# First-batch projections into banks of their own, VectorE side work in short pieces, middle parts on GpSimd

## The chip, the cores and the metric

The kernel runs on one core of a Trainium2 chip. The time is what the device takes from start to end of one execution, in microseconds (us), as the median of several. TensorE (PE) does matmuls and transposes, VectorE (DVE), ScalarE (ACT) and GpSimd (POOL) the elementwise work, SyncE (SP) issues most DMAs; GpSimd issues the indirect ones. Each engine works through its own queue in order, and they meet at semaphores.

## The reference

A small language model tower over 8 sequences of 512 tokens with 128 features: 8 convolution layers, one differential attention block, one mixture-of-experts block. Cut to attention and routing:

```python
q1, k1 = heads(x @ Q1_w.T), heads(x @ K1_w.T + K1_b)      # 8 heads of 16; q2, k2 the same
v = heads(x @ V_w.T)
a1 = softmax(einsum(q1, k1) / scale); a2 = softmax(einsum(q2, k2) / scale)
lam = exp(lambda_q1 * lambda_k1) - exp(lambda_q2 * lambda_k2) + 0.2
o = einsum('bhqk,bhkd->bhqd', a1 - lam * a2, v)
xn = group_norm(o, 4 groups over features and positions) * gn_w + gn_b
h = h + xn @ out_w.T + out_b                              # x above is layernorm(h)
...
router_logits = layernorm(h) @ router_w.T + bias          # 64 experts
topk_p, topk_i = top_k(softmax(router_logits), 6)         # gates are normalised over the 6
slot = rank of the token within its expert; valid = slot < 768
h = h + shared experts + sum of the chosen experts' outputs times their gates
```

## The kernel before

Three blocks follow each other, each with its own buffers: `tower` (convolutions), `attention` and `experts`. The diff touches `attention` only. Batches 0 to 5 are sent to the experts by indirect DMA (144 in all, 24 per batch, from GpSimd, `scatter`); batches 6 and 7 are treated densely.

`attention` has a part for the first batch (`first`) and then a schedule written out by hand: steps (t, g) with t from 0 to 9 and g from 0 to 3, each with 16 units u. A place in it is written (g,u) here: (3,9) is unit 9 of round 3. Every engine walks through the same units and at each place does what its `if (g, u) == ...` lines say. Per unit TensorE computes one 128x512 block of scores for the row maxima (L848, into one of three banks `ps_m`), and VectorE reduces it (L1292). One round later the 16 maxima are turned, split into two bf16 rows (`split_rows`, L1257) and sent through DRAM into two extra rows of the stacks. Two rounds later the scores are computed again with the maxima taken off (L863, two banks `ps_e`), ScalarE takes the exponential (L1032), and TensorE multiplies with the values (`pv`, L835, in groups of four outputs, at units 6, 10, 14 and 2). Three rounds later the result is turned and normalised by `output` (L1267) at unit 10.

Beside that, in step t, lie the side chains of other batches:

- F, batch t+1: `take` and `tokens` bring the batch in, `stats` (L1235) its mean and variance, GpSimd's `norm` (L1096) the rsqrt, `ztok` and the residual H2. Then come four projections into the one bank `psC` (L798). Each result is split into three bf16 parts that add up to the float32: ScalarE writes the float32 `q32` and the high part (`split`, L984), GpSimd subtracts (`take_rest`, L1109), ScalarE rounds the rest to the middle part (`middle`, L997), GpSimd subtracts again (`low`, L1115). SyncE stores the parts to DRAM (`keep_parts`) and loads them back into the stacks in another layout (`load_stack`), from which both score matmuls read.
- T, batch t-1: group norm from (2,14) on. GpSimd computes its rsqrt in `rstd_of` (L1090) from `gvar`; VectorE waits for it at (3,9) (L1322) with `gsc`. Then xn, the output projection at (3,13), and at (3,14) h2c, its statistics and their aggregate `tmv` in one piece (L1334 to L1343). GpSimd makes the rsqrt and R from it.
- R, batch t-2: R is turned at (0,9), router logits at (0,11), then on VectorE the largest eight, the shifted probabilities, the mask M, the gates, the kept ranks Mv and the slots, in blocks at (0,11) to (0,14), (1,0) to (1,2) and (1,6). GpSimd scatters in pieces of 4, 6, 5, 4 and 5, between the splits and the rsqrts, in the order of its own queue.

In `first` the same chain runs for batch 0 with nothing beside it, each projection waiting for the copy of the one before out of `psC`. The last batch's chain runs after all rounds, as a drain, and the experts start when it is done.

## Time and profile before

| | us |
|---|---|
| median of 3 runs | 1405.42 (1405.13 to 1405.62) |
| the profiled execution | 1406.19 |
| its span, first to last instruction | 1404.4 |
| PE busy in it | 1263.6 (90%) |
| DVE busy | 998.1 (71%) |
| ACT busy | 726.6 (52%) |
| POOL busy | 755.1 (54%) |

The mean granted TensorE clock is 0.954 of 2.4 GHz. Matmul records are modelled at their ends and overlap, so a busy TensorE is not one at its limit. The profile's idle time is given per instruction with the engine that ended it; an average over the span mixes the three blocks, so the windows below cut attention out.

### The profile page before, as it was taken

What the parts mean: (1) busy time and instruction counts of PE and PEld (TensorE: products, weight loads), DVE (VectorE), ACT (ScalarE), POOL (GpSimd) and SP (SyncE); (2) the same over time, 40 slices, a digit from 0 to 9 for tenths busy, and PEclk for the clock granted to TensorE, in tenths of its full rate; (3) what the DMA queues carried; (4) which work ended last, traced back from release to release, by engine and by line L of the source; (5) the groups of instructions that cost most, each with busy time, mean ns of one, the idle gap of its engine ahead of it and who ended that gap; (6) DMA issues with size and microseconds to landing.
All of it is one profiled execution on the core that took longest, in us unless ns stands there. A gap on an engine that the chain in (4) does not pass through costs nothing. (4 is left out here: it accounts for less than half of the span.)

```text
span 1404.4 us, 26354 instructions
## 1 busy us (share of the span) xinstructions
PE 1263.6 (90%) x8116; PEld 759.7 (54%) x8116; DVE 998.1 (71%) x2231; ACT 726.6 (52%) x1458; POOL 755.1 (54%) x871
## 2 busy tenths in 40 slices
PE   5999999999847998988989898885799999999995
PEld 5999999999812333333333333232456656444442
DVE  6677777677617889898888787973477764677775
ACT  3555555555523777777767676673344444222221
POOL 2988888888634123767676756551000000577774
PEclk9999999999957999999999999997799999999997
DMA  7970000000043332516060505000688887567897
GB/s 200 406 302 1 0 0 0 0 0 0 2 112 74 88 96 54 143 41 160 22 150 30 135 29 128 12 9 1 214 288 293 282 281 262 165 187 182 195 168 96
DMA packets 98285, 168.79 MB, mean 120 GB/s; under 512 B 18607, under 2 KB 59958, under 8 KB 94998
## 3 DMA queue, kind: packets, MB, share of 16 engines
q1 hardware_dynamic: 88982, 152.17, 34.9%
q0 software_dynamic: 9216, 15.58, 7.0%
q8 instruction: 40, 0.66, 0.2%
q14 instruction: 47, 0.39, 0.1%
HBM read 95.97 MB, written 74.97 MB: 122 GB/s over the span
## 5 line engine op out<-in xcount | busy, mean ns | idle before, releaser
L1292 DVE TENSOR_REDUCE nm<-ps_m 128x1 f32<-128x512 f32 x512 | 328.0, 681 | 70.9 <-PE ps_m L848 68.5
L1032 ACT ACTIVATE ex<-ps_e 128x512 f32<-128x512 f32 x512 | 288.0, 597 | 114.9 <-PE ps_e L863 112.6
L1874 POOL DMA_INDIRECT got<-expert_out,idx x144 | 141.1, 980 | 259.4 <-DMA expert_out<-yt 215.8
L848 PE MATMUL ps_m<-stack 96*128 96x512 bf16 x512 | 200.4, 397 | 42.3 <-DVE nm L1292 30.0
L863 PE MATMUL ps_e<-stack 98*128 98x512 bf16 x512 | 196.2, 385 | 12.3 <-ACT ex L1032 9.7
L1159 POOL DMA_INDIRECT dispatched<-R,sidx x144 | 141.9, 986 | 56.5 <-issue 56.5
L184 POOL TENSOR_TENSOR z_tower<-y_tower,rstd 128x512 f32<-128x512 f32 x128 | 133.1, 1040 | 56.2 <-DVE rstd L467 52.1
L848 PEld LDWEIGHTS ps_m<-stack 96*128 96x128 bf16 x512 | 51.9, 102 | 194.2 <-DVE nm L1292 147.8
L835 PE MATMUL ps_o<-ex,Vx 128*32 128x512 f32 x1024 | 139.6, 617 | 4.2 <-ACT OT L1038 3.4
L350 ACT ACTIVATE sq<-y_tower 128x512 f32<-128x512 f32 x128 | 80.7, 631 | 106.3 <-DVE y_tower L455 106.3
L455 DVE TENSOR_TENSOR y_tower<-y,both 128x512 f32<-128x512 f32 x128 | 88.3, 690 | 61.4 <-PE y L281 56.9
L462 DVE TENSOR_REDUCE sumsq<-sq 128x4 f32<-128x512 f32 x128 | 87.7, 685 | 37.3 <-ACT sq L350 37.3
L1733 ACT ACTIVATE act_g<-pg 128x512 f32<-128x512 f32 x66 | 39.4, 597 | 132.5 <-PE pg L1651 132.5
L863 PEld LDWEIGHTS ps_e<-stack 98*128 98x128 bf16 x512 | 50.0, 98 | 83.2 <-ACT ex L1032 64.7
L234 PE MATMUL t<-ident_t,z_tower 128*128 128x128 f32 x544 | 81.6, 273 | 4.9 <-POOL z_tower L184 2.9
L1753 DVE TENSOR_TENSOR hid<-pu,act_g 128x384 f32<-128x384 f32 x64 | 35.5, 555 | 69.9 <-ACT act_g L1707 69.8
L1701 ACT ACTIVATE xT<-px 128x384 f32<-128x384 f32 x128 | 56.0, 488 | 56.1 <-PE px L1611 55.9
L272 PE MATMUL y<-conv_w,pair 128*128 (+1 forms) x512 | 78.1, 275 | 0.0
L1659 PE MATMUL py<-hid,wdn 128*128 128x512 f32 x128 | 66.5, 602 | 2.8 <-DVE hid L1824 2.8
L1596 PEld LDWEIGHTS py<-wdn,hid 64*128 64x128 f32 x768 | 47.9, 187 | 39.2 <-issue 39.2
L272 PEld LDWEIGHTS y<-conv_w,pair 128*128 128x128 f32 x512 | 67.3, 192 | 0.0
L234 PEld LDWEIGHTS t<-ident_t,z_tower 128*128 128x128 f32 x544 | 63.7, 142 | 6.0 <-POOL z_tower L184 3.6
(229 smaller groups left out, 2749.9 us busy)
## 6 DMA issues: line engine op xcount, KB each, us to landing
dispatched<-zrow SPq DMA_DIRECT2D x48, 512.0 KB, 5.6
rows<-dispatched SPq DMA_DIRECT2D x32, 768.0 KB, 5.2
expert_out<-yt SPq DMA_DIRECT2D x32, 768.0 KB, 3.8
gates_spread<-dense_gates SPq DMA_DIRECT2D x128, 128.0 KB, 3.5
parts_scratch<-parts SPq DMA_DIRECT2D x32, 384.0 KB, 2.5
stack<-parts_scratch SPq DMA_DIRECT2D x32, 384.0 KB, 7.0
stack<-parts_scratch SPq DMA_DIRECT2D x32, 256.0 KB, 5.9
wgu<-in_experts_gu SPq DMA_DIRECT2D x64, 128.0 KB, 2.1
```

What stands on the lines that cost most here:

```text
L184: pool.tensor_tensor(z[:, c % RING], y[:, c % RING], rstd[:, c % RING, :].unsqueeze(2).to_broadcast([P, QT, D]), ALU.mult).then_inc(z_read ...
L234: last = pe_.transpose(dst[:, q * P:(q + 1) * P], src[:, q, :], ident[:])
L272: last = pe_.matmul(mid[:, h, :], pair[:, s, h * P:(h + 1) * P], W[:, layer, n, 1, :], start=True, stop=True)
L455: dve.tensor_tensor(y[:, c % RING].rearrange("p (e h) d -> p e (h d)", e=2), ps_y[c % 2][:].rearrange("p (e h) d -> p e (h d)", e=2), both ...
L462: dve.tensor_reduce(sumsq[:, c % RING, :], sq[:, c % 2, :].rearrange("p (q d) -> p q d", q=QT), AX.X, ALU.add).then_inc(sumsq_ready, 1)
L835: last = pe.matmul(ps_o[32 * j:32 * j + 32, :], Vx[p][:, c, 2 * gg + j % 2, :], ex[:, 4 * (c % 2) + j, :], start=(c == 0), stop=(c == QT - 1))
L848: pe.matmul(ps_m[M_BANK[u]][:], stack[par][2 * mp_][0:KT, h, q * P:(q + 1) * P], stack[par][2 * mp_ + 1][0:KT, h, :], start=True, stop=Tru ...
L863: pe.matmul(ps_e[u % 2][:], stack[p][2 * m_ + 1][0:KM, h, c * P:(c + 1) * P], stack[p][2 * m_][0:KM, h, :], start=True, stop=True).then_in ...
L1032: act.activation(ex[:, 4 * (c % 2) + u % 4, :], ps_e[u % 2][:], ACT.Exp, scale=float(HD) ** -0.5).then_inc(exp_done, 1)
L1159: pool.indirect_dma_start(dram["rows_x"], bass.IndirectOffsetOnAxis(ap=sidx[:, q, k:k + 1], axis=0), R[par][:, q, :], None, bounds_check=E ...
L1292: dve.tensor_reduce(nm[:, g % 2, u:u + 1], ps_m[M_BANK[u]][:], AX.X, ALU.max, negate=True).then_inc(max_ready, 1)
L1874: pool.indirect_dma_start(got[m % NG][:, k, :], None, dram["rows_y"], bass.IndirectOffsetOnAxis(ap=idx[:, m, k:k + 1], axis=0)).then_inc(g ...
```

## The change

For the first batch, the four projections go into four different PSUM banks without waiting for each other; high, middle and rest parts get buffers of their own (some lent by `ex`, which is not in use yet). VectorE computes `ztok` and takes the rest straight from PSUM. The lambda exponentials of ScalarE move from the very start to behind the first values.

In the rounds, ScalarE's `middle` is gone: GpSimd's `lower_parts` computes rest, middle (by a subtraction with bf16 output) and low in one go; `q32` becomes two buffers. On GpSimd split 0 of round 1 stands ahead of the wait for the scatters. On VectorE `split_rows` is done in two pieces at units 3 and 4, `output` in three at units 10 to 12, `stats` in three at (0,5) to (0,7), the statistics of h2c at (3,15), (0,0) and (0,1), and the router's chain is spread over (0,12) to (2,0), with sums and gates behind Mv instead of ahead of it. ScalarE's exponential of `prob` moves from (0,13) to (1,1).

```diff
@@ sync, first
-                keep_parts(0, 0)
-                keep_parts(0, 1)
-                load_stack(0, 0, 0)
...
+                for j in range(4):
+                    sp.wait_ge(parts_ready, j + 1).then_inc(sp_passed, 1)
+                    sp.dma_start(dram["parts"][j].rearrange("a p t -> p a t"), first_parts[j]).then_inc(stored[j], 16)
+                    if j >= 1:
+                        load_stack(0, j - 1, 0)
                 load_stack(0, 3, 0)
@@ tensor, first
+                pe.wait_ge(zT_ready, 1)
                 for j in range(4):
-                    project(0, j)
-                values(0)
+                    pe.matmul(first_proj[j][:], wproj[:, j, :], zT[:], start=True, stop=True).then_inc(proj_done, 1)
...
@@ scalar
-            act.wait_ge(lam_ready, 1)
-            act.activation(lam[:, 0, :], lam[:, 1, :], ACT.Exp).then_inc(lam_ready, 1)
...
             def split(b, j):
...
-                act.activation(q32[:], psC[:], f, **bias)
+                act.activation(q32[:, j % 2], psC[:], f, **bias)
                 act.activation(parts[:, j % 2, PLACE[j % 2][0], :], psC[:], f, **bias).then_inc(hi_ready, 1)
-
-            def middle(b, j):
-                n = 4 * b + j
-                act.wait_ge(rest_ready, n + 1)
-                act.activation(parts[:, j % 2, PLACE[j % 2][1], :], rest[:], ACT.Copy).then_inc(mid_ready, 1)
...
+                for j in range(5):
+                    if j < 4:
+                        bias = {"bias": kbias[:, j:j + 1]} if j % 2 else {}
+                        act.wait_ge(proj_done, j + 1)
+                        act.activation(first_parts[j][:, PLACE[j % 2][0], :], first_proj[j][:],
+                                       ACT.Identity if j % 2 else ACT.Copy, **bias).then_inc(hi_ready, 1)
+                    if j >= 1:
+                        act.wait_ge(rest_ready, j)
+                        act.activation(first_parts[j - 1][:, PLACE[(j - 1) % 2][1], :], first_rest[j - 1], ACT.Copy
+                                       ).then_inc(mid_ready, 1)
@@ gpsimd
+            def lower_parts(b, j):
+                n = 4 * b + j
+                pool.wait_ge(hi_ready, n + 1).then_inc(pool_passed, 1)
+                pool.wait_ge(parts_ready, n).then_inc(pool_passed, 1)
+                hi = parts[:, j % 2, PLACE[j % 2][0], :]
+                pool.tensor_tensor(rest[:], q32[:, j % 2], hi, ALU.subtract).then_inc(rest_ready, 1)
+                pool.tensor_tensor(parts[:, j % 2, PLACE[j % 2][1], :], q32[:, j % 2], hi, ALU.subtract
+                                   ).then_inc(mid_ready, 1)
+                pool.wait_ge(mid_ready, n + 1).then_inc(pool_passed, 1)
+                pool.tensor_tensor(parts[:, j % 2, PLACE[j % 2][2], :], rest[:], parts[:, j % 2, PLACE[j % 2][1], :],
+                                   ALU.subtract).then_inc(parts_ready, 1)
...
                 if g == 1:
+                    if F:
+                        lower_parts(t + 1, 0)
                     if earlier and routed_to_slots(t - 3):
...
                     if F:
-                        take_rest(t + 1, 0)
-                        low(t + 1, 0)
-                        take_rest(t + 1, 1)
-                        low(t + 1, 1)
-                        take_rest(t + 1, 2)
+                        lower_parts(t + 1, 1)
@@ vector, step
-                    if u == 3 and has(t, g, "Mprev"):
-                        split_rows(mn)
-                    if u == 10 and has(t, g, "Xprev"):
+                    if u in (3, 4) and has(t, g, "Mprev"):
+                        split_rows(mn, u - 3)
+                    if u in (10, 11, 12) and has(t, g, "Xprev"):
...
-                        if (g, u) == (0, 5):
-                            stats(b)
+                        if g == 0 and u in (5, 6, 7):
+                            stats(b, u - 5)
...
+                        if (g, u) == (3, 15):
                             dve.wait_ge(h2_ready, b + 1)
-                            for q in range(QT):
+                            for q in (0, 1):
+                                dve.bn_stats(tstats[:, q, :], h2c[:, q, :])
+                    b = t - 2
+                    if has(t, g, "R"):
+                        if (g, u) == (0, 0):
+                            for q in (2, 3):
                                 last = dve.bn_stats(tstats[:, q, :], h2c[:, q, :])
                             last.then_inc(t_chain, 1)
+                        if (g, u) == (0, 1):
...
                                 last = dve.bn_aggr(tmv[:, q, :], tstats[:, q, :])
                             last.then_inc(t_var, 1)
```

The router's pieces after it: logit (0,12); max (0,13) and (0,14); prob (0,15); match_replace (1,0) and (1,1); M (1,2); Mv (1,5); slot1 (1,6); lsum and gsum (1,7); grec (1,8); gate (1,9); slot1 times Mv (1,13); its largest eight (1,14) and (1,15); sidx (2,0).

## Rows read from the trace of the kernel before

**Rows 1.** Windows, gsc to gsc: length; busy PE, PEld, DVE, ACT, POOL; clock; DMA.
```profile
527.44:593.90 66.46, 60.99 (x355) 22.94 (x354) 56.99 (x146) 48.69 (x91) 36.23 (x41) 1.00 0.36 89
...
660.52:728.63 68.11, 60.86 (x344) 23.03 (x342) 57.23 (x145) 48.16 (x89) 46.35 (x54) 0.97 0.35 91
...
796.74:866.09 69.35, 62.49 (x344) 23.48 (x342) 56.93 (x146) 48.14 (x89) 46.30 (x54) 0.95 0.33 81
866.09:929.07 62.98, 54.57 (x312) 18.63 (x314) 54.82 (x137) 39.18 (x72) 31.34 (x40) 0.97 0.11 27
```
**Rows 2.** Waits, 660.52 to 728.63 us: who for whom, total us, times, longest.
```profile
DVE nm L1292 <- PE ps_m L848: 7.3, 12, 1.7
...
POOL dispatched L1159 <- issue: 7.0, 24, 0.4
POOL rest L1113 <- ACT parts L995: 4.0, 2, 2.9
POOL parts L1117 <- ACT parts L1000: 3.7, 4, 1.1
...
POOL tve L1092 <- DVE tmv L1342: 1.9, 1, 1.9
```
**Rows 3.** Timeline of DVE: start, length, instruction, [idle before and its releaser].
```profile
660.52 0.16 DVE L1323 TENSOR_TENSOR gsc<-grs,gnw 128x1 f32<-128x1 f32 x1 [1.63 <-POOL grs L1094]
...
665.13 0.68 DVE L1334 TENSOR_TENSOR h2c<-psC,H 128x512 f32<-128x512 f32 x1
...
666.86 0.38 DVE L1342 BATCH_NORM_AGGREGATE tmv<-tstats 128x2 f32<-128x6 f32 x4
...
671.34 0.69 DVE L1292 TENSOR_REDUCE nm<-ps_m 128x1 f32<-128x512 f32 x1 [1.73 <-PE ps_m L848]
```
**Rows 4.** Timeline of PE, the same place.
```profile
667.87 0.39 PE L848 MATMUL ps_m<-stack 96*128 96x512 bf16 x1 [1.76 <-DVE nm L1292]
```
**Rows 5.** Window just behind it, columns as in rows 1.
```profile
668.92:672.33 3.41, 3.41 (x14) 1.18 (x15) 1.65 (x5) 1.25 (x3) 3.20 (x5) 0.50 0.00 0
```
**Rows 6.** Timeline of POOL from split 2 to the rsqrt of the group norm.
```profile
634.08 1.16 POOL L1113 TENSOR_TENSOR rest<-q,parts 128x512 f32<-128x512 f32 x1 [1.13 <-ACT parts L995]
636.19 1.15 POOL L1117 TENSOR_TENSOR parts<-rest,parts 128x512 bf16<-128x512 f32 x1 [0.95 <-ACT parts L1000]
...
658.45 0.97 POOL L1159 DMA_INDIRECT dispatched<-R,sidx  x1 [0.30 <-issue]
659.44 0.28 POOL L1092 TENSOR_SCALAR gve<-gvar 128x1 f32<-128x1 f32 x1
```
**Rows 7.** Timeline of all engines, first batch.
```profile
385.28 0.64 ACT L970 ACTIVATE hc<-X 128x512 f32<-128x512 f32 x1
...
391.19 3.14 POOL L1102 TENSOR_SCALAR ztok<-htok,fmv,frstd 128x128 f32<-128x128 f32 x4 [0.22 <-POOL frstd L1094]
...
396.18 2.07 PE L803 MATMUL psC<-zT,wproj 128*128 128x512 f32 x2 [0.69 <-ACT zT L982]
...
402.21 3.79 SPq L718 DMA_DIRECT2D parts_scratch<-parts  x2
...
406.52 1.91 SPq L731 DMA_DIRECT2D stack<-parts_scratch  x3
...
418.11 1.98 PE L848 MATMUL ps_m<-stack 96*128 96x512 bf16 x4 [6.13 <-DMA stack<-parts_scratch]
```
**Rows 8.** Timeline of DVE in the drain: the same operation as ztok's, on DVE.
```profile
976.49 1.68 DVE L1348 TENSOR_SCALAR R<-h2c,tmv,trstd 128x128 f32<-128x128 f32 x4 [1.69 <-POOL trstd L1094]
```
**Rows 9.** Timeline at the end of the last batch's chain.
```profile
985.19 0.42 DVE L1378 TENSOR_TENSOR M<-repl,logit 128x256 bf16<-128x256 f32 x1
...
986.92 0.42 DVE L1402 SCALAR_TENSOR_TENSOR Mv<-psC,M 128x256 f32<-128x256 f32 x1
987.53 0.72 POOL L1139 TENSOR_TENSOR picks<-gate,Mv 128x256 f32<-128x256 f32 x1 [8.71 <-DVE Mv L1402]
```
**Rows 10.** One line's instructions: times of one in ns, min/median/max; first and last start.
```profile
L1280 DVE TENSOR_TENSOR otok<-on x32: 291/293/1073, 470.0 to 963.9; 128x128 f32<-128x128 f32 x32
```

## What the change should do to the time

> **What bounds the kernel now.** I read the busy line and the slices of the page first. They show three stages: the tower up to 383 us, attention from there to 988 us, the experts after it. The diff touches attention alone, and the chain of the page ends in TensorE work of the experts, which start when attention is over; so what attention saves or loses should reach the end one to one. Attention I then cut at one instruction that comes once per batch, the first of VectorE after its wait for the group norm's rsqrt (gsc, L1323; unit 9 of round 3, "(3,9)" below) [rows 1]. The five windows from 527.44 to 866.09 are the full rounds, t = 2 to 6, 338.65 us together, 67.7 each. In 68.11 us VectorE is busy 57.2, TensorE 60.9, GpSimd 46.4. None is full, so I asked who waits [rows 2]: VectorE 7.3 us for max matmuls; GpSimd's largest waits are 4.0 and 3.7 us for ScalarE's parts, and 7.0 more lie between its indirect DMAs, where it cannot be used. VectorE's timeline shows the pattern [rows 3]: a long side block at (3,14), from h2c at 665.13 to the aggregate's end at 667.24, is free of reductions; TensorE has three banks for maxima, runs out of them and sits 1.76 us [rows 4]; soon after its granted clock is 0.50, the 1.2 GHz level, for 3.41 us [rows 5], and VectorE then waits 1.73 us for TensorE at 671.34 [rows 3]. So bursts on one side make idle time on both.
> GpSimd has a serial stretch of its own [rows 6]. From the third split of the next batch (rest at 634.08, which waited for ScalarE) it works in order through two splits and 15 indirect DMAs, the last at 658.45, then gve at 659.44; VectorE waited 1.63 us for the result at 660.52 [rows 3]. That is 26.4 us from (1,14) to (3,9) that no faster VectorE shortens.
>
> **The change, part by part.**
> 1. The first batch. ScalarE's hc no longer stands behind the lambda exponentials and their table load: 385.28 [rows 7] becomes about 383.6, -1.7 us. ztok moves from GpSimd (3.14 us) to VectorE, where the same four operations took 1.68 us in the drain, partly beside GpSimd [rows 8]; now H2's add starts beside them on GpSimd, so I take 1.9, and 1.4 us are saved with the handover. The first projection goes from 396.18 to about 393.1. The four projections then follow each other without waiting for copies, but ScalarE's new order puts the second high part ahead of the first middle part, so the first store (402.21, 6.0 us after the projection) comes 6.5 us after it, at 399.6. The first stack load needs that store's landing and the second store's issue: both are about 402.5, where it was 406.52, -4.0 us. From there the transfers set the first max matmul at 418.11, 11.6 us behind the first load, and I keep these 11.6. The gain is 4.0; its bounds are 2.5 (the transfers take part of it back) and 5.5 (transfers closer together too). The table load and the lambda work fall into the wait for the stacks; without that cover they would cost 1.3 us and more.
> 2. VectorE's work in pieces. No work is taken away. Output at (x,10) becomes three pieces, split_rows two, stats three, h2's statistics go to (3,15), (0,0) and (0,1) behind more reductions, and the router's chain spreads over (0,12) to (2,0). Between gsc and the third split (41.7 us of a 68.1 us period) VectorE idles about 3.6 us, half of it in the gap after (3,14) [rows 3]; 0.8 us of slot work moves behind it. All of that back is 4.4 us; none is 0. The aggregate now ends some 8.5 us after gsc, not 6.7 [rows 3], and GpSimd, free 5.3 us after gsc, waits 3.2 instead of 1.9 [rows 2]: hidden for TensorE, since R is turned at (0,9), but it is on GpSimd's serial queue.
> 3. The middle parts on GpSimd. Per batch ScalarE loses four operations with their waits, GpSimd gains four of 1.16 us (the price of its neighbour with bf16 output [rows 6]) and loses 3.7 us of waits for ScalarE's middle parts [rows 2]. One split takes 3.5 us there instead of 3.26, so the stretch from (1,14) to (3,9) grows from 26.4 to 27.0 us. Behind the waiting GpSimd are the scatters and then gve, for which VectorE with all its reductions waits. Splits 0 and 1 come behind five more scatters of the earlier batch; they end about 37 us after gsc, just as split 2 becomes ready. The scatter's landing (1.3 us) is now hidden behind split 0.
> 4. GpSimd's sum for a full period: 46.4 busy + 7.0 between DMAs + 1.5 of short waits for itself + 4.5 new + 0.6 for its own mid_ready = 60.0, and 3.2 of waiting for the aggregate: 63.2. By the path: 41.7 - 4.4 + 27.0 = 64.3. If I count a third of the 3.6 us idle as still there, 65.4. VectorE's 57.2 and TensorE's 60.9 (which include the slow stretch) stay below. GpSimd becomes the bound, VectorE's wait at (3,9) grows from 1.6 to 2 to 4 us, and TensorE's gap with it.
>
> **The sum.** Up to 527.44: -4.0 for the start, -0.5 in the first batch's rounds, -1.0 in the second's, which have no routing: -5.5. Five periods of 65.4 = 327.0 against 338.65: -11.6. The window 866.09 to 929.07 has no next batch to split; the same pieces and no stretch behind splits: 62.98 becomes 59.5, -3.5. After it -0.5 for the last gaps of the max rounds, and +1.1 in the drain: the last batch's lsum, gsum and gate now stand behind Mv instead of in its shadow; M ends at 985.6, Mv could start at 986.7, and 1.36 us of that chain follow, so picks starts at 988.6, not 987.53 [rows 9]. Total -19.9. The profiled execution had 1406.19 us (span 1404.4, 1.8 around it), 0.8 above the median of the runs; 1405.4 - 19.9 = 1385.5.
>
> **A rule against the change.** One VectorE operation with both inputs in SBUF, otok, took 0.29 us in most of its 32 places and up to 1.07 [rows 10]; the long ones I find while GpSimd runs a tensor operation. Such a collision costs 0.4 to 0.8 us. The Trainium skill, "SBUF — State Buffer", section "SBUF: two separate sides", says why: VectorE with two SBUF inputs and a GpSimd operation that reads SBUF exclude each other, and the later one stands still until the first is done. By that rule, the trace agrees.
> As a mechanism of this kernel: 28 more GpSimd operations of 1.16 us, each of which meets or is met by one such VectorE operation. At 0.4 us apiece on the serial queue or on VectorE that is 28 x 0.4 = 11 us, of which those beside VectorE's wait at (3,9) are hidden, say a third: 7.5 us, and the time is 1393.
>
> **The rivals.**
> - Collisions eat part of it: 1393, as above. For it speaks that GpSimd's queue has no slack left; against it that most GpSimd work here is indirect DMAs and not tensor operations. Chance 0.14.
> - The rounds hardly gain: the wait at (3,9) takes the place of the one after (3,14), TensorE sits 3 us, its clock falls there instead, and the wout matmuls and h2c behind it are late, so the aggregate is late on GpSimd's queue. A slow stretch costs 1 to 2 us: 67.0 per period, -3.6 for five, -5.5 - 1.5 + 0.6 for the rest: 1395 to 1397. Chance 0.19.
> - Better than thought: all gaps close, 63.2 per period (-22.6), start -5.5, 1374 to 1377. Against it: every chance wait falls on a queue without slack. Chance 0.09.
> - The first batch's part does not do what it says: transfers give back all but 1 us: 1388.5, inside the forecast's range. Chance 0.04.
> - Slower: GpSimd as the bound, with a period over 69.3 us. The rest gives -8.4 us, so the point from which it decides is (338.65 + 8.4)/5 = 69.4 us; that needs 5 us above 64.3, as 1.2 us per split when ScalarE's split 2 has to wait for a store that now starts later, plus two slow stretches of the clock. At 71 us the time is 1405.4 - 8.4 + 16.4 = 1413. Chance 0.06.
> The forecast itself, periods of 64.3 to 66.5 and a start of -3 to -5, has 0.48, from 1379 to 1392.
>
> **Range and chances.** What can be told from no change is about 0.2%, 2.8 us. The range from 1376 to 1400 leaves out the slower case, most of the no-change case and the best part of the better one. Faster by over 0.2% (below 1402.6) are all cases but the last, less 0.05 for the upper end of the no-gain case: 0.89; within it 0.05, slower 0.06.
>
> **What would show it.** Right: the first stack load about 4 us earlier, the first max matmul near 414; no VectorE block over 1.2 us between reductions; no granted clock of 0.50 right after (3,14); gsc to gsc 65 to 66 us with VectorE's wait for grs at 2 to 4 us and GpSimd without waits for ScalarE's high parts of split 2; picks of the last batch 1 us later after M. Wrong: a wait for grs that is no longer than now (then GpSimd is not the bound), periods of 67 or more, otok at 0.7 us in most places, or a first load that starts early with a max matmul that does not.

## The result, and the profile after

The changed kernel took 1388.89 us (median of four runs, 1385.81 to 1391.85) where the kernel before took 1405.29 in the same session: 0.9883 of it, 95% interval 0.986 to 0.9906. The forecast was 1385.5, with a range from 1376 to 1400. The profiled execution is the 1385.81 one (span 1384.0), 3.1 us under its median; that of before was 0.8 over its own. I compare the two traces first and come to the median at the end.

Windows of the changed kernel, gsc to gsc (its line is now L1346), columns as in [rows 1]: a first period, two full ones, and t = 7. A slow stretch, here and below, is a stretch with a granted TensorE clock of 0.50 (1.2 GHz).

```profile
520.94:585.42 64.48, 61.13 (x355) 22.93 (x354) 56.29 (x146) 46.64 (x87) 40.72 (x45) 1.00 0.36 95
585.42:652.06 66.64, 61.51 (x338) 22.81 (x338) 57.72 (x145) 46.15 (x85) 50.60 (x58) 0.95 0.35 94
652.06:716.76 64.70, 60.65 (x350) 22.82 (x346) 58.21 (x146) 46.12 (x85) 50.71 (x58) 1.00 0.40 97
...
846.79:907.48 60.69, 52.87 (x311) 18.37 (x314) 53.22 (x138) 39.08 (x72) 31.34 (x40) 1.00 0.11 27
```

The first gsc stands at 520.94 instead of 527.44 (-6.5; forecast -5.5). The five periods take 325.85 instead of 338.65 (-12.8; forecast -11.6), t = 7 takes 60.69 instead of 62.98 (-2.3; forecast -3.5), and from the last but one gsc to the drain's picks it is 59.11 instead of 58.46 (+0.65; forecast +0.6). The sum is -20.9, of which -20.4 reach the end of the span (the prediction's own terms add up to -20.0, not the -19.9 it wrote). ScalarE's busy time fell by 2.0 us per period, GpSimd's rose from 46.35 to 50.71 [rows 1].

Part of the periods' 12.8 us is the clock. Before, the five periods held four slow stretches of 3.4 us; now they hold three, two of them in the 66.64 us period and one in the fourth (65.35 us). Where neither has one, a full period fell from 66.6 (the second one before) to 64.7 us, by 1.9 us.

The first batch, all engines; it answers to [rows 7].

```profile
383.41 0.66 ACT L974 ACTIVATE hc<-X 128x512 f32<-128x512 f32 x1 [3.23 <-PEq L43]
389.15 2.61 DVE L1260 TENSOR_SCALAR ztok<-htok,fmv,frstd 128x128 f32<-128x128 f32 x4 [1.78 <-POOL frstd L1103]
389.30 1.32 POOL L1109 TENSOR_TENSOR H<-htok,outb 128x512 f32<-128x512 f32 x1 [0.18 <-POOL frstd L1103]
...
393.63 1.22 PE L822 MATMUL ps_e<-zT,wproj 128*128 128x512 f32 x1 [0.69 <-ACT zT L986]
399.88 1.48 SPq L749 DMA_DIRECT2D parts_scratch<-parts  x2
403.00 1.26 SPq L736 DMA_DIRECT2D stack<-parts_scratch  x2
414.17 1.44 PE L855 MATMUL ps_m<-stack 96*128 96x512 bf16 x3 [14.36 <-DMA stack<-parts_scratch]
```

hc, the projection, the store, the load and the first max matmul are within 0.6 us of the forecast's places; the matmul is 3.94 us earlier. ztok took 2.61 us on VectorE, not 1.9: GpSimd's H2 add ran beside it until 390.62, and the third of ztok's four operations started just then.

Waits from 652.06 to 716.76, answering to [rows 2].

```profile
DVE nm L1315 <- PE ps_m L855: 3.3, 7, 0.8
POOL tve L1101 <- DVE tmv L1372: 3.1, 1, 3.1
...
POOL dispatched L1174 <- DVE sidx L1459: 0.9, 1, 0.9
POOL rest L1126 <- ACT parts L1002: 0.9, 1, 0.9
```

VectorE's wait for maxima fell from 7.3 to 3.3 us, GpSimd's waits for ScalarE from 7.7 to 0.9, and a new one of 0.9 for sidx is there. At the start of the same window, VectorE's timeline:

```profile
652.06 0.16 DVE L1346 TENSOR_TENSOR gsc<-grs,gnw 128x1 f32<-128x1 f32 x1 [0.81 <-POOL grs L1103]
...
656.42 0.68 DVE L1357 TENSOR_TENSOR h2c<-psC,H 128x512 f32<-128x512 f32 x1
...
659.62 0.37 DVE L1372 BATCH_NORM_AGGREGATE tmv<-tstats 128x2 f32<-128x6 f32 x4
```

The wait for grs was 2.3, 0.8, 1.9, 1.1 and 1.9 us at the ends of the five periods, where 2 to 4 was forecast. Behind the longest, TensorE stood too:

```profile
586.63 0.39 PE L855 MATMUL ps_m<-stack 96*128 96x512 bf16 x1 [1.64 <-DVE nm L1315]
```

A slow stretch followed at 588.0. That is what the rival "the rounds hardly gain" described, in one period of five.

**Two legs.** I cut each period where ScalarE has the third split's high part ready (its (1,14)). Leg one, gsc to there, is the rounds' pace; leg two, from there to the next gsc, is GpSimd's serial stretch. The two legs of one period before:

```profile
660.52:701.93 41.41, 35.72 (x204) 13.93 (x202) 36.87 (x105) 29.40 (x55) 26.24 (x33) 0.96 0.19 52
701.93:728.63 26.70, 25.14 (x142) 9.10 (x140) 20.36 (x41) 18.76 (x36) 20.11 (x21) 1.00 0.61 152
```

and of the changed kernel:

```profile
652.06:688.43 36.37, 34.36 (x206) 13.51 (x202) 34.78 (x96) 28.00 (x52) 28.28 (x35) 1.00 0.26 63
688.43:716.76 28.33, 26.29 (x144) 9.30 (x144) 23.43 (x51) 18.12 (x33) 22.42 (x23) 1.00 0.56 141
```

Leg one lost 5.0 us, leg two gained 1.6. The 5.0 include the slow stretch that only the period before has in its leg one; its neighbour without one (593.90 to 633.81) is 39.91 us long, 3.5 more than the changed kernel's. In leg one VectorE is now busy 34.8 of 36.4 us and TensorE 34.4. Around the cut, operations of VectorE and GpSimd meet: the two run at the same time and VectorE's takes longer than alone. Timeline of both, the same period:

```profile
681.52 1.18 POOL L1127 TENSOR_TENSOR parts<-q,parts 128x512 bf16<-128x512 f32 x1
681.96 0.77 DVE L1434 SCALAR_TENSOR_TENSOR gsum<-lsum,gsum 128x4 f32<-128x4 f32 x1
...
682.87 1.17 POOL L1130 TENSOR_TENSOR parts<-rest,parts 128x512 bf16<-128x512 f32 x1 [0.18 <-POOL parts L1127]
683.43 0.89 DVE L1440 TENSOR_TENSOR gate<-prob,grec 128x256 f32<-128x256 f32 x1
...
686.66 1.17 POOL L1130 TENSOR_TENSOR parts<-rest,parts 128x512 bf16<-128x512 f32 x1 [0.18 <-POOL parts L1127]
686.85 1.13 DVE L1303 TENSOR_TENSOR otok<-on 128x128 f32<-128x128 f32 x1
...
691.21 1.16 POOL L1130 TENSOR_TENSOR parts<-rest,parts 128x512 bf16<-128x512 f32 x1 [0.18 <-POOL parts L1127]
691.33 1.08 DVE L1459 SCALAR_TENSOR_TENSOR sidx<-v,none 128x32 int32<-128x32 f32 x1
```

Alone these take 0.14, 0.42, 0.28 and 0.19 us: 2.8 us longer in all. Each started inside one of GpSimd's split operations and ended 0.03 to 0.3 us behind its end.

### The profile page after: what moved, and what is told of

Read it like the earlier page. It is cut to its first block and busy times, and to the rows that moved or that the text cites. A ratio compares the mean times of both kernels' runs of the same rounds, so it can differ in the third digit from the quotient of the medians.

```text
span 1384.0 us, 26337 instructions
## 1 busy us (share of the span) xinstructions
PE 1253.4 (91%) x8116; PEld 756.4 (55%) x8116; DVE 1001.3 (72%) x2235; ACT 709.6 (51%) x1426; POOL 783.3 (57%) x895
## 5 line engine op out<-in xcount | busy, mean ns | idle before, releaser
L1315 DVE TENSOR_REDUCE nm<-ps_m 128x1 f32<-128x512 f32 x512 | 339.1, 680 | 63.9 <-PE ps_m L855 60.7
L1174 POOL DMA_INDIRECT dispatched<-R,sidx x144 | 142.1, 987 | 64.7 <-issue 46.0
L1864 DVE TENSOR_TENSOR hid<-hid,act_g 128x512 f32<-128x512 f32 x66 | 45.7, 692 | 30.7 <-ACT act_g L1773 30.7
```

Source lines behind the costliest of these rows:

```text
L1174: pool.indirect_dma_start(dram["rows_x"], bass.IndirectOffsetOnAxis(ap=sidx[:, q, k:k + 1], axis=0), R[par][:, q, :], None, bounds_check=E ...
L1315: dve.tensor_reduce(nm[:, g % 2, u:u + 1], ps_m[M_BANK[u]][:], AX.X, ALU.max, negate=True).then_inc(max_ready, 1)
```

## Experiments

**Theory 1**: the bound of a full period is the loop of the two legs. **Theory 2**: GpSimd's whole queue is. **Theory 3**: the meetings take what VectorE could have saved. Beside them stood the questions what each part of the change is worth, and why the runs of the changed kernel differ by 6 us. Runs of one session share a chip; "before" is the kernel before on it. "Mean period" is that of the same five windows in the profiled run.

| session | kernel | median, us | less before | mean period |
|---|---|---|---|---|
| A | before | 1407.76 | | 67.73 (first profile) |
| A | first_only | 1406.08 | -1.7 | 68.26 |
| A | mid_on_act | 1396.31 | -11.5 | 66.21 |
| A | again | 1389.83 | -17.9 | 65.00 |
| A | gve_early | 1382.71 | -25.1 | 62.84 |
| B | before | 1406.60 | | |
| B | first_mid | 1409.88 | +3.3 | 68.92 |
| B | early_no_read (one run) | 1376.01 | -30.6 | 62.37 |
| B | one_input | 1376.46 | -30.1 | 62.17 |
| B | one_input_gate | 1388.72 | -17.9 | 64.74 |
| C | before | 1409.09 | | |
| C | gate_4 | 1381.43 | -27.7 | 62.43 |
| C | rounds_only | 1396.75 | -12.3 | 65.05 |
| C | scat19 (one run) | 1387.10 | -22.0 | 65.63 |
| C | again2 | 1391.49 | -17.6 | 65.02 |

**again**: the changed kernel, no edit.

> The changed kernel once more, to see its level and why its four runs lie 6 us apart (1385.8 to 1391.9) where those of the kernel before lie within 0.5. Theory A (the clock): the number of stretches with a granted clock of 0.50 differs from run to run; each costs about 1.7 us, so the mean clock of a run at 1391 would be lower than 0.962 by some 0.003 and follow the time. Theory B (meetings): GpSimd's tensor operations and VectorE's operations with two SBUF inputs now meet in most periods, and small shifts decide how long; then runs differ at one and the same mean clock. Median expected 1388.9, with a spread of 4 to 6 us.

Ratio 0.9875 (0.9853 to 0.9896), runs from 1386.29 to 1395.21. Its rounds are those of the first profile, but its t = 7 is not. The window of t = 7 and one inside it:

```profile
847.41:911.16 63.75, 55.92 (x311) 19.65 (x314) 53.25 (x138) 39.18 (x72) 31.35 (x40) 0.95 0.11 27
865.10:871.90 6.80, 6.80 (x28) 2.99 (x24) 4.30 (x14) 3.29 (x6) 4.78 (x7) 0.50 0.05 14
```

With 6.8 us at 1.2 GHz in it, it is 3.1 us longer. The runs' mean clocks support theory A only roughly (0.956 with 1395.21, 0.963 with 1386.29, but 0.962 with 1392.10). The second place where runs differ was seen only with again2, below.

**first_only**: the kernel before with the first batch's part alone:

```diff
-                for j in range(4):
-                    project(0, j)
-                values(0)
+                for j in range(4):
+                    pe.matmul(first_proj[j][:], wproj[:, j, :], zT[:], start=True, stop=True).then_inc(proj_done, 1)
...
```

> The kernel before with the first batch's part of the change alone (four PSUM banks with buffers of their own, ztok on VectorE, the new order of ScalarE, lambda later). If the parts add up and the trace of the changed kernel is right: first max matmul at 414.2 instead of 418.1, the batches' rounds unchanged at 67.7 per full period, 1405.3 - 4.0 = 1401.3 (1400.8 to 1402). Rival: the rounds are bound elsewhere and take the start back (the transfers of the stacks, or a longer stretch at the low clock where the rounds begin): 1403.5 to 1405.5.

The ratio is 0.999 (0.9979 to 1.0002). The first max matmul came at 414.38, 3.7 us earlier, but the five periods took 341.32 us against 338.65. Each of them holds a stretch at 1.2 GHz, as this one:

```profile
660.13:728.25 68.12, 60.88 (x344) 23.11 (x342) 57.24 (x145) 48.23 (x89) 46.42 (x54) 0.97 0.35 91
```

and before two of the five had none (66.46 us [rows 1] and 66.62), two had one and the last had two (69.35, against 68.42 here). The difference of 2.7 us lies where the slow stretches differ, so in this profile it went into the clock. The rival had it right here: the interval of the ratio reaches from 3.0 us faster to 0.3 us slower and leaves the 4 us out.

**mid_on_act**: the changed kernel, the middle parts back on ScalarE.

```diff
+                        for j, when in enumerate(((1, 5), (1, 12), (2, 1), (2, 8))):
+                            if (g, u) == when:
+                                middle(b, j)
...
-                pool.tensor_tensor(parts[:, j % 2, PLACE[j % 2][1], :], q32[:, j % 2], hi, ALU.subtract
-                                   ).then_inc(mid_ready, 1)
```

> The changed kernel with the middle bf16 parts of batches 1 to 7 back on ScalarE, at the places they had; VectorE's short pieces and GpSimd's new order stay. Theory A (the pieces bring the period down, the place of the middle parts matters little): GpSimd saves 1.16 us per split and waits about as long for ScalarE instead; full periods 65 to 66 us, time 1387 to 1392. Theory B (the middle parts on GpSimd are what frees the stretch from split 2 to the rsqrt): each split waits about 1 us longer, GpSimd's splits 0 and 1 end after split 2 is ready, period 66.5 to 67.5, time 1397 to 1403. Theory C (meetings with GpSimd's tensor operations are what is left on VectorE): four of twelve such operations fewer, 0.9 us less per period, time 1382 to 1385.

1396.3, between A and B. The two legs of a period without a slow stretch:

```profile
655.47:694.14 38.67, 34.40 (x204) 13.49 (x202) 34.76 (x99) 29.14 (x55) 26.07 (x33) 1.00 0.21 56
694.14:721.37 27.23, 25.16 (x142) 8.94 (x140) 20.72 (x49) 18.75 (x35) 20.15 (x21) 1.00 0.59 146
```

Leg one is 2.3 us longer than in the changed kernel, and leg two 1.1 shorter. ScalarE's queue is why leg one is longer, by the waits of the whole period:

```profile
ACT parts L1007 <- POOL rest L1134: 4.0, 2, 2.4
...
PE ps_e L870 <- ACT ex L1049: 3.1, 4, 2.1
```

The middle part stood on ScalarE waiting for GpSimd's rest with the exponentials queued behind it, and TensorE waited for those; in the changed kernel this last wait is 0.6 us. The gain is not on GpSimd, as theory B had it, but in what ScalarE no longer waits for. C fell too: four tensor operations fewer made nothing faster.

**gve_early**: the changed kernel, the group norm's rsqrt two indirect DMAs earlier.

```diff
-                cuts = (0, 4, 10, 15, 19)
+                cuts = (0, 4, 10, 13, 19)
```

> The changed kernel with one number changed: the step that makes the group norm's rsqrt stands two indirect DMAs earlier in GpSimd's order, which then run behind it, where GpSimd waits 3.1 us for the token statistics. Theory A (the loop that bounds a period is VectorE from gsc to unit (1,14), 41 us, and then GpSimd from split 2 to the rsqrt, 28 us, with VectorE waiting 1 to 2 us for it): the wait for grs, 0.8 to 2.3 us per period, goes, and full periods fall by about 1.5 us: 1388.9 - 6 x 1.5 = 1380 (1378 to 1382). Theory B (TensorE with 60.7 busy of 64.7 us, or its maxima, is the bound, and what is saved at the wait comes back as waits for maxima): 1386 to 1389. Theory C (GpSimd's whole queue is the bound): the same DMAs still stand in it, 1388 to 1390.

Ratio 0.9831 (0.9813 to 0.985): 7.1 us under again by the medians, and 0.7 above theory A's range. Four of its five periods are 63.01 to 63.06 us, the wait at gsc is gone in all of them, and GpSimd's wait for tmv fell from 3.1 to 1.2. The two legs:

```profile
647.00:683.70 36.70, 35.07 (x211) 13.60 (x210) 34.87 (x97) 28.67 (x54) 29.96 (x37) 1.00 0.28 69
683.70:710.05 26.35, 24.32 (x136) 8.90 (x140) 23.33 (x50) 17.42 (x32) 20.67 (x22) 1.00 0.50 133
```

Leg two lost 2.0 us with GpSimd's work the same in sum. That speaks for theory 1 and against theory 2. Leg one hardly changed (36.70 for 36.37).

**first_mid**: before, with the first batch's part and the middle parts on GpSimd (lower_parts and GpSimd's order as in the change); VectorE's blocks stay long.

```diff
-                act.activation(q32[:], psC[:], f, **bias)
+                act.activation(q32[:, j % 2], psC[:], f, **bias)
...
-                        take_rest(t + 1, 0)
-                        low(t + 1, 0)
+                        lower_parts(t + 1, 0)
```

> The kernel before with the first batch's part and the middle bf16 parts on GpSimd, in the new order of GpSimd; VectorE keeps its long blocks. With first_only it gives what the middle parts do without the pieces (with them they gave 1396.3 - 1389.8 = 6.5 us). Theory A (the middle parts free the serial stretch from split 2 to gsc, whatever VectorE does): full periods 66 to 67 where first_only has 68.1, time 5 to 8 us below first_only's, about 1399. Theory B (they pay only together with the pieces, since the long blocks of VectorE hold TensorE up anyway): 1404 to 1407, periods of 68 us.

It is slower than before, 1.0022 (1.001 to 1.0034), and above the ranges of both theories. The two legs:

```profile
662.80:703.92 41.12, 34.08 (x203) 13.38 (x202) 38.07 (x105) 28.45 (x53) 28.36 (x35) 1.00 0.22 62
703.92:731.42 27.50, 25.43 (x142) 9.08 (x140) 21.15 (x42) 18.10 (x34) 22.36 (x23) 1.00 0.59 134
```

Leg one is as long as before's (41.41) although the clock is full; VectorE is busy 38.1 us of it (36.9 before), and leg two is 0.8 longer. The middle parts on GpSimd gave 6.5 us with short pieces (mid_on_act to again) and cost about 5 with long blocks (first_only to first_mid, each less its own before). The two edits are not quite the same: first_mid also brings GpSimd's new order, which mid_on_act keeps. How much of the 5 us is the order was not tested. The added VectorE time is where operations meet (59.22 busy per period against 57.24); that this alone made it slower was not separated from the rest.

**early_no_read**: gve_early without SBUF reads in the splits; the middle and low parts of batches 1 to 7 are left out.

```diff
-                pool.tensor_tensor(rest[:], q32[:, j % 2], hi, ALU.subtract).then_inc(rest_ready, 1)
...
+                for k, done in enumerate((None, rest_ready, None, mid_ready, None, parts_ready)):
+                    m = pool.memset(rest[:], 0.0).then_inc(done or dum, 1)
```

> The kernel with the early rsqrt (gve_early); in the splits of batches 1 to 7 each of GpSimd's three operations that read SBUF is replaced by two memsets of 0.59 us, about the same time on GpSimd without a read, so the middle and low bf16 parts of these batches are left out. Theory A (what lengthens VectorE's operations with two SBUF inputs is GpSimd reading SBUF beside them): gsum, gate, otok and sidx of a full period take 0.16, 0.42, 0.29 and 0.19 us instead of 0.76, 0.89, 1.12 and 1.08, neglam's product 0.17 instead of 1.17; VectorE's busy time falls from 58.2 to about 54 us per period and the period from 63.05 to 60.5 to 62, where TensorE (59.4 busy) and GpSimd's queue (63.05 less 3.3 of waits = 59.8) stand next. Theory B (any GpSimd operation does it, through its write too): the long times stay, period 63.

gsum 0.14, gate 0.41, otok 0.28 at most 0.293, sidx 0.19: no meeting is left in the full periods, and VectorE's busy time is 54.8. A is right on the mechanism, but not on its worth: the mean period is 62.4, above the 60.5 to 62 that it gave. The legs:

```profile
647.03:683.40 36.37, 34.86 (x206) 13.72 (x204) 34.46 (x101) 27.99 (x53) 29.65 (x43) 1.00 0.27 65
683.40:709.42 26.02, 24.79 (x141) 8.98 (x140) 20.32 (x45) 17.94 (x33) 19.79 (x27) 1.00 0.60 148
```

Leg one is what it is in the changed kernel with its meetings, 36.37, though VectorE has done 101 operations in it and not 96; leg two, with 3 us less on VectorE, is only 0.3 shorter than in gve_early. The meetings cost VectorE 3.4 us a period and the period 0.5 to 0.7, so theory 3 falls as the main account. The memsets with their handovers were a little slower on GpSimd, and the wait at gsc came back at 1.0 to 1.5 us, so a further gain of up to that may be hidden.

**one_input**: gve_early, with otok and sidx as sums inside one tile.

```diff
-                    dve.tensor_tensor(otok[:, :, 2 * gg:2 * gg + 2, :], on[:, :, 0:2, :], on[:, :, 2:4, :], ALU.add
+                    dve.tensor_reduce(otok[:, :, 2 * gg:2 * gg + 2, :],
+                                      on[:].rearrange("p q (k c) d -> p q c d k", k=2), AX.X, ALU.add
...
-                            dve.scalar_tensor_tensor(out=sidx[:], in0=v8[:], scalar=-1.0, in1=none[:],
+                                dve.tensor_reduce(sidx[:], none[:].rearrange("p k q e -> p q e k"), AX.X, ALU.add
```

> gve_early with two VectorE operations written so that each has one input tensor: otok as a sum over pairs inside the tile on (0.4 us expected, by lsum's reduction of as many elements, against 0.28 alone and 1.12 beside GpSimd's tensor operations), sidx as a sum over pairs of one tile. Same results, same places. Theory A (the number of SBUF inputs decides): otok never over 0.5 us, sidx about 0.2, GpSimd's wait for sidx (0.92) gone, full period 63.05 - 0.7 - 0.9 = 61.5 (61 to 62.5), time 6 x 1.5 = 9 us below gve_early's 1382.7, if TensorE does not hold it. Theory B (they meet whatever their inputs are): 63 us, 1381 to 1384.

sidx needs one more short operation for it. Ratio 0.9785 (0.9762 to 0.9808), the lowest of all: 5 us more off its own before than gve_early, where 9 were expected. otok's times, minimum, median and maximum of 32, in gve_early and here:

```profile
L1303 DVE TENSOR_TENSOR otok<-on x32: 279/281/1127, 466.0 to 934.4; 128x128 f32<-128x128 f32 x32
```

```profile
L1303 DVE TENSOR_REDUCE otok<-on x32: 407/414/425, 465.1 to 931.1; 128x128 f32<-128x256 f32 x32
```

With one input it was never lengthened. The legs are 36.70 and 25.63: the 0.7 us of GpSimd's earlier wait for sidx (0.9, now none) is what the period lost; otok's 0.7 us is not to be seen in leg one. The period came to 62.2 and not 61.5.

**one_input_gate**: one_input, with the router's sums, reciprocal and gate four units earlier.

```diff
-                        if (g, u) == (1, 7):
+                        if (g, u) == (1, 3):
                             dve.wait_ge(prob_exp, b + 1)
...
-                        if (g, u) == (1, 9):
+                        if (g, u) == (1, 5):
                             dve.wait_ge(r_chain, r_count(b, 7))
```

> one_input, and the router's sums, reciprocal and gate four units earlier, at (1,3) to (1,5) instead of (1,7) to (1,9), where GpSimd issues indirect DMAs and no tensor operation. Theory A (a meeting needs a tensor operation of GpSimd; indirect DMAs do no harm): gsum 0.16 and gate 0.42 us, 1.1 us less on VectorE per period, full period 60.5 to 61.5, time 3 to 6 us below one_input. Theory B (TensorE's 59.4 us with its own waits is the bound by then, at about 61.5): no further gain, within 1 us of one_input.

Both theories miss: three of the five periods are 65.6 to 65.8 us long, and the time is 12.3 us over one_input's. Timelines of GpSimd, VectorE and TensorE:

```profile
679.73 1.19 POOL L1126 TENSOR_TENSOR rest<-q,parts 128x512 f32<-128x512 f32 x1
680.85 1.17 POOL L1127 TENSOR_TENSOR parts<-q,parts 128x512 bf16<-128x512 f32 x1
...
679.42 2.88 DVE L1441 TENSOR_TENSOR gate<-prob,grec 128x256 f32<-128x256 f32 x1
...
682.97 0.39 PE L855 MATMUL ps_m<-stack 96*128 96x512 bf16 x1 [2.49 <-DVE nm L1316]
```

The gate came 0.3 us ahead of a pair of GpSimd's operations without a wait between them and stood until the second was done; in the four periods that have this order it took 2.86 to 2.96 us. TensorE had all three banks full and sat 2.49 us, and from 683.5 its clock was 0.50 for 3.4 us: leg one became 40.7 us. The period is 3.5 us longer with the slow stretch; the fourth of these periods, without one, is 64.47 us, 2.3 longer. So a meeting costs next to nothing where VectorE has maxima in hand, and 2.3 to 3.5 us where it stands long enough to stop TensorE.

**gate_4**: the same with the gate one unit earlier.

```diff
-                        if (g, u) == (1, 5):
+                        if (g, u) == (1, 4):
                             dve.wait_ge(r_chain, r_count(b, 7))
...
+                    pool.wait_ge(rows_out, b + 1).then_inc(pool_passed, 1)
```

(The added wait of GpSimd belongs to the two batches that are not scattered, behind the five full periods.)

> one_input with the router's sums at (1,3) and the reciprocal and the gate at (1,4), one unit earlier than in one_input_gate, where the gate came 0.3 us ahead of the first split's two operations that follow each other without a wait and stood for 2.9 us. In one_input unit (1,4) lies at 672.0 to 672.9 us and GpSimd's first tensor operation of the splits at 674.07, so the gate is through 1 us before it. Theory A (a meeting costs what is left of GpSimd's operation and of those that follow without a gap): gate 0.42 us, gsum 0.16, no gap of 2.5 us on TensorE, full periods 61 to 61.7, time 1370 to 1376. Theory B (the place (1,3) to (1,5) itself is bad, since it delays maxima that TensorE needs or Mv): periods of 64 us and more, 1385 to 1390.

gate 0.42 and gsum 0.14, and no gap on TensorE; the period is 62.43, 0.9802 (0.979 to 0.9815), level with one_input within the intervals, and not the 61 to 61.7 us of theory A. Two meetings, 1.1 us together, went and another came: slot1 times Mv took 1.25 us instead of 0.41. A is right about what a meeting costs and wrong about its worth, as theory 3 was.

**rounds_only**: the changed kernel with the first batch's part undone (first_only's edit the other way round).

```diff
-                for j in range(4):
-                    pe.matmul(first_proj[j][:], wproj[:, j, :], zT[:], start=True, stop=True).then_inc(proj_done, 1)
+                for j in range(4):
+                    project(0, j)
...
```

> The changed kernel with the first batch's part undone: its projections go through psC one by one, ztok on GpSimd, lambda's exponentials ahead of hc, as in the kernel before. Theory A (the part's 4 us of the start arrive, whatever the rounds do): first max matmul at 418.1 instead of 414.2, time 4 us (3 to 5) over the changed kernel in again2. Theory B (its gain is given back in slow stretches of TensorE's clock, as first_only's median, 1.7 us below the kernel before, suggests): 0 to 2 us over again2.

0.9911 (0.9895 to 0.9927), 5.3 us over again2; by the two intervals the difference is known to about 3 us. The first max matmul stands at 417.91, the periods are those of the changed kernel (64.70 without a slow stretch). Theory A fits better here. The part's 4 us arrive in short-piece rounds, and hardly (1.7 us) in the old ones.

**scat19**: the changed kernel without 5 of each routed batch's 24 indirect DMAs.

```diff
-                    if earlier and routed_to_slots(t - 3):
-                        scatter(t - 3, 1 - par, 19, 24)
```

> The changed kernel without 5 of the 24 indirect DMAs of each routed batch, those between GpSimd's mask sums and its first split; those rows are not dispatched. GpSimd has 6.4 us less to do per period, ahead of splits 0 and 1. Theory A (the bound is the loop of VectorE up to (1,14) and GpSimd from split 2 on; GpSimd waited 0.9 us for split 2 anyway): gsc to gsc 64.7 as before, within 1.0 us, by where the earlier splits now meet VectorE. Theory B (GpSimd's whole queue, 63 of 65 us, is the bound, as my prediction had it in its sum): 59 to 61 us.

The two legs of the last full period:

```profile
788.24:824.60 36.36, 35.01 (x210) 13.83 (x206) 34.61 (x98) 27.99 (x53) 23.45 (x30) 1.00 0.20 49
824.60:852.22 27.62, 25.41 (x142) 9.00 (x140) 21.32 (x48) 17.96 (x34) 22.43 (x23) 1.00 0.55 138
```

GpSimd has 5 us less busy time in leg one (23.45), and leg one is 36.36 as before. With slow stretches two periods were even 66.8 and 67.1, outside theory A's 1.0 us too. GpSimd's work in leg one could shrink by 5 us without a gain, so theory 2 falls.

**again2**: the changed kernel on the chip of rounds_only.

> The changed kernel once more, on the chip of this call, as the measure for rounds_only and gate_4: 1387 to 1392, periods of 64.7 us without a slow stretch of TensorE's clock and 66.2 to 66.7 with one.

1391.49, 0.9869 (0.9854 to 0.9884). Its profiled run, 1394.46, shows where 8.6 us lie against the 1385.81 one. 2.8 are there before attention starts, ScalarE's timeline:

```profile
386.25 0.66 ACT L974 ACTIVATE hc<-X 128x512 f32<-128x512 f32 x1 [3.23 <-PEq L43]
```

(383.41 in the first profile). The tower is not touched. 1.8 of the 2.8 us stand there already at its start: ScalarE's fourth `sq` comes at 20.89 us instead of 19.13, before any slow stretch. The other 1.0 is there at 41 us, behind slow stretches at 28.3 and 38.5 us, where the first profile has only the one at 28.2. 3.1 more lie in t = 7 (63.80), as in again, 1.5 between the first max matmul and the first gsc, and 2.2 behind t = 7; its five periods are 0.8 shorter in all.

## Why the prediction was right, and where it was not

1. **The start**: right in its places (projection, store, load, matmul within 0.6 us) and in its sum (4.0 forecast, 3.94 in the profile, 5.3 by medians of rounds_only and again2, with 3 us of uncertainty). ztok was mis-sized, 2.61 for 1.9 us, and its end did not matter by more than the 0.5 us of the projection. The rival "gives back" came true only with the old rounds (first_only).
2. **The pieces**: leg one went from 41.4 to 38.7 us with the pieces (and GpSimd's new order, which no run separates from them) and to 36.4 with the middle parts. The step said up to 4.4 back, a third of 3.6 not: its sum, -3.2, was mis-sized; it measured -5.0, of which 1.5 are the slow stretch. The idle time that it started from was too small: VectorE idled 4.5 us in leg one (41.41 less 36.87), not 3.6, and idles 1.6 now (36.37 less 34.78). And 2.1 us of VectorE's busy time left leg one, not 0.8 (96 operations instead of 105). What it missed is that ScalarE's middle parts, waiting for GpSimd, held the exponentials: that is 2.3 of the 5.0, and the forecast had counted only GpSimd's side. The aggregate at 7.9 us behind gsc and GpSimd's wait of 3.1 were forecast at 8.5 and 3.2.
3. **GpSimd's stretch**: forecast 27.0, measured 28.1 (GpSimd's start of split 2 to gsc, 26.4 before). The missed term is the wait of 0.9 us for sidx, which the change puts at (2,0), where it meets the last operation of split 2.
4. **"GpSimd becomes the bound"** failed as the step put it: its queue's sum of 63.2 us bounds nothing (scat19). Its serial stretch does, as leg two of the loop (gve_early). VectorE's wait at gsc was 0.8 to 2.3, not 2 to 4, since leg one and leg two are a chain, and only what GpSimd ends after VectorE arrives at (3,9) is a wait. By the prediction's own sign a wait for grs no longer than now (1.6 us) meant that GpSimd is not the bound; it was shorter in two of the five periods. GpSimd also still waited 0.9 us for the high part of split 2, which the signs had ruled out. What sets leg one at 36.4 to 36.7 us stays open: it kept that length with 5 us less on GpSimd (scat19) and without meetings (early_no_read).
5. **t = 7** was right in the profiled run alone (-2.3 of -3.5). In again and again2 it is 63.75 and 63.80, 0.8 us over before. The cover that I named for the later aggregate, "R is turned at (0,9)", is gone there. TensorE's timeline of the changed kernel, and before:

```profile
862.63 0.66 PE L787 MATMUL psC<-ident,R 128*128 128x128 f32 x4 [2.33 <-POOL R L1220]
```

```profile
882.53 0.65 PE L784 MATMUL psC<-ident,R 128*128 128x128 f32 x4 [0.19 <-POOL R L1208]
```

   GpSimd's indirect DMAs stand still in that window in both kernels, as here, and tve comes 11 us behind gsc (11.5 before) where in most other periods of the changed kernel it comes 8.1 behind:

```profile
855.46 0.98 POOL L1174 DMA_INDIRECT dispatched<-R,sidx  x1 [6.15 <-issue]
```

   Before, TensorE reached the turn just in time; now it is early, waits 2.3 to 2.7 us, and in again and again2 a slow stretch followed. The wait grows as the rest gets faster: 3.67 us in gve_early and 4.33 in one_input, whose t = 7 took 63.88 and 64.83 us. What holds the indirect DMAs there was not tried.
6. **The drain**: M to picks 3.33 us instead of 2.34; forecast +1.1, measured +1.0.

```profile
963.26 0.42 DVE L1414 TENSOR_TENSOR M<-repl,logit 128x256 bf16<-128x256 f32 x1
...
964.71 0.42 DVE L1421 SCALAR_TENSOR_TENSOR Mv<-psC,M 128x256 f32<-128x256 f32 x1 [1.02 <-PE psC L962]
966.59 0.72 POOL L1154 TENSOR_TENSOR picks<-gate,Mv 128x256 f32<-128x256 f32 x1 [9.70 <-DVE gate L1440]
```

7. **The rule and its rival**: the rule of the Trainium skill, "SBUF — State Buffer", section "SBUF: two separate sides", is borne out by early_no_read: without a read on GpSimd's side no VectorE operation with two SBUF inputs is long in the full periods. Two measurements differ from it, and they decide. It says that whichever starts first keeps the shared ports for its whole instruction; the gate of one_input_gate started first and stood all the same, through two GpSimd operations of their usual length. And otok lay wholly inside an operation of GpSimd's ztok, which reads SBUF too, in 30 places of eleven profiles, and took 0.28 to 0.29 us in 29 of them. The rival's price (7.5 us) was wrong, for the places where they meet have slack: what is shown of it is sidx, GpSimd's wait of 0.9 us per period, of which one_input got 0.7 back.

The median is 3.4 us above the forecast. The profiled run was 1385.81, 0.3 above it, and that closeness is partly luck: in the period shown leg one came out 1.8 us shorter than the forecast's -3.2, leg two 1.1 longer, and the slow stretches, which the sum did not count, took back some of the rest; the start gained 1.0 more and t = 7 gained 1.2 less than forecast. What lies between that run and the slower ones is seen in again2 alone: mostly t = 7 and the tower.

## What to carry to other kernels

Cut a period at the handovers between engines and time the legs; a sum of an engine's busy time and waits is no bound. Before moving work between engines ask which in-order queue stands behind the moved step's wait: the middle parts paid because exponentials stood behind them, and together with GpSimd's new order they cost about 5 us while VectorE still had long blocks. Where a step that others wait for stands behind DMAs that nobody waits for, put it first: one number gave 7 us.

## What the hardware showed that I had not expected

- A VectorE operation with two SBUF inputs can stand through two GpSimd operations: 2.88 us for a gate of 0.42, when the two follow each other without a wait (1.19 and 1.17 us), although its own start comes 0.3 us before theirs.
- Indirect DMAs on GpSimd do not lengthen such an operation: in the profiles of the changed kernel (three) and gve_early otok took 0.28 to 0.30 us in all 43 places wholly inside one, and 0.66 to 1.13 in the 24 that started inside a split operation that writes parts.
- A period with one stretch of 3.4 us at 1.2 GHz is in most cases 1.5 to 1.6 us longer than its neighbour without (66.2 for 64.70, 68.1 for 66.5), but it was only 0.7 longer in the first profile (65.35 for 64.70), where the stretch came 38 us behind gsc and the next wait for grs was shorter, 1.1 us for 1.9. And whether one follows a gap of TensorE differs between runs of one kernel: after the 2.65 us of again it did, after the 2.33 us of the first profile not. Between the first profile and again2's, t = 7 makes 3.1 us and the tower 2.8 of a spread of 9 us, more than some parts of the change are worth. What decides them was not tried.
